# Squares of both texts summed by GpSimd, and the last chunk of a projection placed among the transposes

## The chip, the cores and the metric

The program runs on the 8 cores of one Trainium2 chip. The batch of 16 is split, two examples ("batches", or "texts" with their "audios") to a core, and the cores do not talk to each other. The metric is the device time in microseconds (us) of the slowest core. Each core has TensorE (PE) for matmuls, VectorE (DVE), ScalarE (ACT) and GpSimd (POOL) for the rest, and SyncE (SP) to issue DMAs.

## The reference

Cross attention with layer norms, in float32:

```python
text_p  = einsum('bld,dh->blh', H_l, W_text) + b_text      # 512 rows, 512 -> 512
audio_p = einsum('bsd,dh->bsh', H_a, W_audio) + b_audio    # 512 rows, 384 -> 512
Q = layer_norm(text_p, g1, beta1)
K = layer_norm(audio_p, g2, beta2)
V = audio_p
scores = einsum('blh,bsh->bls', Q, K) / sqrt(512)
alpha = softmax(scores, axis=-1)
H_hyper = einsum('bls,bsh->blh', alpha, V)
H_hyper = einsum('blh,hk->blk', H_hyper, W_out) + b_out
return layer_norm(H_hyper + H_l, g_out, beta_out)
```

## The kernel before

Every float32 operand of a product is cut in two: a high part that TensorE takes in its fast format (`fp32r`) and a low part with the rest. A product is then three matmuls: high x high, high x low, low x high. ScalarE makes most high parts (`normed_hi`, `probs_hi`, `probs_ctx_hi`), VectorE the low parts (`normed_lo`, `probs_lo`, `probs_ctx_lo`), which read the whole, the high part and write the difference.

The projections are kept transposed: 4 chunks (`KH`) of 128 hidden columns on the partitions, 512 rows along the free dimension. `W_text`, `W_audio` and the biases have their means taken out beforehand, so a layer norm needs only the sum of squares over the hidden columns, which lie across partitions and chunks. For that, each chunk is squared (ScalarE, `square`), the four squares are added to one tile (VectorE, `add_square`, with `side.added` counting), and that tile is summed across the partitions. For the audio GpSimd does this with `partition_all_reduce` (L1022). For the text TensorE does it, with a matmul against a matrix of ones into a PSUM bank (`sum_text_squares`, L324), once for each batch. `inverse_deviation` (ScalarE, L519) then takes the logarithm and the exponential of minus half of it, `norm` (VectorE, L782) multiplies the chunk by the result, and the high and low parts follow. `Side` holds what belongs to text and audio: buffers, banks and semaphores.

Every engine runs one list of instructions, written out by hand and in order. Semaphores are counters: `wait_ge` holds the engine, and all that is queued behind, until a counter has the value. TensorE's list: projections of both audios; `wv_product` (the value weights times the output weights); text 0's projection (`project_text0`); text 1's (`project_text1`, one output chunk after the other into banks S[0] to S[3]) with the first sum of squares behind its second chunk; `scores(0, t)` for the four tiles t of 128 rows; the transposes of the attention weights (`transpose_probs0`, 16 blocks of 128 x 128 into S[j]), with the second sum of squares ahead of the fourth row; the products of the attention weights with the audio (`probs_ctx`), the output, and the same for batch 1. A transposed column j goes into S[j], from which VectorE or ScalarE must first have read text 1's chunk j (`add_bias`, `text.biased`). The scores of a tile wait for the normed low parts of text and audio. For each scores tile VectorE finds the maximum and makes a bias of it (`score_max`, L796), and ScalarE then takes the exponential (`exps`, L536). `context_lo0` makes low parts of audio rows, `add_residual` (GpSimd) issues two DMAs that add a row to both texts' residuals.

Of the kernel before, what the change touches and what calls it, by code (L numbers as in the profile page):

```python
# [14 lines left out]
def cross_attention(nc, x_rows, x_cols, ctx_rows, ctx_cols, w_text, w_audio, w_audio_t, w_out, vectors, b_out,  # L15
# [7 lines left out]
    P = 128  # L23
# [14 lines left out]
    def done(b, per_batch, i):  # L38

        return b * per_batch + (i + 1)  # L40
# [5 lines left out]
    with ctx:  # L46
# [3 lines left out]
        def sem(name):  # L50
            return ctx.enter_context(nc.semaphore(name))
# [96 lines left out]
            sem("xT_hi_of_batch1_made"), sem("xT_lo_of_batch1_made"), sem("cT_hi_of_batch1_made"), sem("cT_lo_of_batch1_made"))  # L148
        s_cThi_first = sem("cT_hi_first_chunk_made")
# [21 lines left out]
        audio = Side("audio", cT_in, cT_hi, cT_lo, wa_hi, wa_lo, KD, k_raw_of, k_squares, kT_hi_of, kT_lo_of, 1, G2,  # L171
                     BETA2, (S, R), (S[3], S[3]))

# [69 lines left out]
        def _(pe):  # L243
# [79 lines left out]

            def sum_text_squares(b):  # L324

                pe.wait_ge(text.biased, done(b, KH, KH - 1))
                pe.wait_ge(text.added, done(b, KH - 1, KH - 2))
                nc.tensor.matmul(text.stats[b][:, :], ones[:, :], text.squares[:, 0, :], start=True,  # L328
                                 stop=True).then_inc(text.summed, 1)

            def wv_product(k):
# [37 lines left out]

            def transpose_probs0(t):  # L370

                pe.wait_ge(s_exp, t + 1)
                for j in range(T):
                    if t == 0:
                        pe.wait_ge(text.biased, done(1, KH, j))
                    if t == 0 and j == 3:
                        pe.wait_ge(audio.normed, 2 * KH)
                    transpose_prob(t, j)
# [72 lines left out]
            probs_ctx(0, 1)  # L451
# [28 lines left out]
        def _(act):  # L480
# [34 lines left out]
            def square(side, b, c):  # L515
                act.wait_ge(side.biased, done(b, KH, c))
                nc.scalar.activation(side.squares[:, c, :], side.raw[b][c], ACT.Square).then_inc(side.squared, 1)  # L517

            def inverse_deviation(side, b):  # L519

                sums = audio.squares[:, 1, :] if side is audio else text.stats[b][:, :]
                act.wait_ge(side.summed, done(b, 1, 0))
                if b and side is audio:
                    act.wait_ge(text.biased, 2 * KH)
# [202 lines left out]
        def _(dve):  # L727
# [28 lines left out]
            def add_bias(side, b, c):  # L756

                dve.wait_ge(side.product_made, done(b, KH, c))
                if c == 2 or side is text:
                    dve.wait_ge(side.biased, done(b, KH, c - 1))  # L760
# [5 lines left out]
            def add_biases(side, b, cs=(2, 3)):  # L766
                for c in cs:
                    add_bias(side, b, c)

            def add_squares(side, b, cs=range(1, KH)):  # L770
                for c in cs:
                    add_square(side, b, c)

            def add_square(side, b, c):

                dve.wait_ge(side.squared, done(b, KH, c))
                if c > 1:
                    dve.wait_ge(side.added, done(b, KH - 1, c - 2))
                nc.vector.tensor_tensor(side.squares[:, 0, :], side.squares[:, 0, :], side.squares[:, c, :],  # L779
                                        ALU.add).then_inc(side.added, 1)  # L780
# [163 lines left out]
            add_squares(text, 1, (2,))  # L944
            score_max(0, 1)
            for c in range(2):
                norm(audio, 1, c)
            score_max(0, 2)
            for c in (2, 3):
                norm(audio, 1, c)  # L950
            add_squares(text, 1, (3,))
            normed_lo(audio, 1, 0)
            score_max(0, 3)
            normed_lo(audio, 1, 1)
            normed_lo(audio, 1, 2)
# [47 lines left out]
        def _(pool):  # L1003
# [17 lines left out]

            def sum_audio_squares(b):  # L1022
                pool.wait_ge(audio.added, done(b, KH - 1, KH - 2))
                nc.gpsimd.partition_all_reduce(audio.squares[:, 1, :], audio.squares[:, 0, :], P,  # L1024
                                               bass.bass_isa.ReduceOp.add).then_inc(audio.summed, 1)

# [47 lines left out]

            sum_audio_squares(0)
# [67 lines left out]
```

## Time and profile before

| what | value |
|---|---|
| median of 3 runs | 137.43 us (136.99 to 138.07) |
| time of the profiled execution | 137.13 us |
| its span, slowest core | 134.8 us (133.6 to 134.8 over the cores) |
| PE busy | 127.3 us, 94% of the span, 509 matmuls |
| DVE / ACT / POOL busy | 91.4 / 82.1 / 35.0 us |
| granted TensorE clock, mean of a core | 0.819 to 0.822 of 2.4 GHz |

The profile is one execution on the slowest core, in us from its first instruction. The time is about 2.3 us above the span, for what lies around it. Busy time is a sum over each engine's instructions. Matmuls overlap at their ends, so the distance from one start to the next is what a matmul costs, and the busy time overstates it. "Idle before" is the time in which the engine waited, with what ended it. Names of tiles are those of the buffers, which are reused: `cT_in`, `xT_hi` and `k_last` hold batch 1's audio from its projection on, `q_raw` the text before its high and low parts.

### The profile page before, as it was taken

How to read it: one execution, taken by the hardware profiler on the slowest of the kernel's cores; microseconds unless marked ns; L12 is line 12 of the kernel's file. 1: busy time of each engine (PE TensorE's matmuls, PEld its weight loads, DVE VectorE, ACT ScalarE, POOL GpSimd, SP SyncE). 2: the span in 40 equal slices, each digit the busy share in tenths (PEclk: the TensorE clock that was granted, in tenths of full speed). 3: DMA queues.
4: the chain of work that ended last, by engine and by line, in shares of the span. 5: the costliest groups of instructions: out<-in, count | busy, mean ns of one | idle time of the engine just before them, and what ended most of it. 6: DMA issues, size and time to landing. Idle time of an engine off the chain costs nothing.

```text
span 134.8 us, 1534 instructions; the slowest of 8 cores (133.6 to 134.8 us)
## 1 busy us (share of the span) xinstructions
PE 127.3 (94%) x509; PEld 106.1 (79%) x509; DVE 91.4 (68%) x154; ACT 82.1 (61%) x169; POOL 35.0 (26%) x35
## 2 busy tenths in 40 slices
PE   7899999999999999999999899999999999999930
PEld 7788888888888887888888588888888988888820
DVE  0538974989999368599999869657432583222781
ACT  3569718999996370796275777670674623733460
POOL 2001000089700070003600000100799000683430
PEclk9998888888888888888888888888888888888885
DMA  4999999998499929990000167080002200022224
GB/s 116 196 294 323 298 187 303 359 325 299 119 299 237 300 52 187 194 193 16 0 0 0 35 139 215 5 233 0 0 0 78 78 0 5 0 78 78 78 78 156
DMA packets 8118, 18.71 MB, mean 139 GB/s; under 512 B 944, under 2 KB 1712, under 8 KB 7728
## 3 DMA queue, kind: packets, MB, share of 16 engines
q1 hardware_dynamic: 6336, 13.52, 33.0%
q0 software_dynamic: 1632, 4.98, 17.5%
q10 hardware_dynamic: 144, 0.13, 0.3%
q8 instruction: 4, 0.07, 0.2%
q14 instruction: 2, 0.02, 0.0%
HBM read 14.43 MB, written 2.10 MB: 123 GB/s over the span
## 4 chain that ended last, share of the span: by engine, by line
PE 91%; DMA 3%; ACT 2%; DVE 1%; issue 0%; DVEq 0%; ACTq 0%
PE bank L253 37%; PE bank L279 14%; PE bank L419 12%; PE bank L298 9%; PE bank L345 7%; PE bank L366 3%; DMA k_raw<-in_w_audio 3%; PE bank L474 2%; PE bank L328 2%; PE bank L399 1%; PE bank L318 1%; PE bank L403 1%; PE bank L321 1%; PE bank L400 1%; PE bank L317 1%; ACT wa_hi L487 1%
## 5 line engine op out<-in xcount | busy, mean ns | idle before, releaser
L1024 POOL PARTITION_ALL_REDUCE k_squares<-k_squares x2 | 6.5, 3246 | 29.3 <-DVE k_squares L779 29.3
L538 ACT ACTIVATE probs<-bank,s_bias 128x512 f32<-128x512 f32 x8 | 5.5, 688 | 12.4 <-DVE s_bias L800 12.4
L731 DVE TENSOR_TENSOR cT_lo<-bank,cT_hi 128x512 fp32r<-128x512 f32 x6 | 4.2, 692 | 8.9 <-ACT cT_hi L482 8.9
L419 PE MATMUL bank<-wv_hi,cT_hi 128*128 128x512 f32 x21 | 9.2, 437 | 0.0
L419 PE MATMUL bank<-wv_lo,cT_hi 128*128 128x512 f32 x21 | 9.1, 433 | 0.0
L419 PE MATMUL bank<-wv_hi,cT_lo 128*128 128x512 f32 x21 | 9.1, 433 | 0.0
L798 DVE TENSOR_REDUCE s_max<-bank 128x1 f32<-128x512 f32 x8 | 5.5, 685 | 5.1 <-PE bank L253 5.1
L253 PE MATMUL bank<-pT_hi,c_hi 128*128 128x512 f32 x20 | 8.7, 433 | 0.0
L253 PE MATMUL bank<-pT_lo,c_hi 128*128 128x512 f32 x20 | 8.7, 433 | 0.0
L253 PE MATMUL bank<-pT_hi,c_lo 128*128 128x512 f32 x20 | 8.7, 433 | 0.0
L1067 POOL TENSOR_TENSOR y<-y,cT_in 128x512 f32<-128x512 f32 x4 | 5.1, 1281 | 11.4 <-ACT y L568 11.4
L533 ACT ACTIVATE qT_hi<-q_raw,cols 128x512 fp32r<-128x512 f32 x8 | 5.6, 722 | 3.0 <-DVE q_raw L785 3.0
L785 DVE SCALAR_TENSOR_TENSOR q_raw<-q_raw,cols,bank 128x512 f32<-128x512 f32 x8 | 5.6, 741 | 2.0 <-ACT bank L528 2.0
L253 PE MATMUL bank<-xT_hi,qT_hi 128*128 128x512 f32 x16 | 6.9, 433 | 0.0
L253 PE MATMUL bank<-kT_hi,qT_lo 128*128 128x512 f32 x16 | 6.9, 433 | 0.0
L253 PE MATMUL bank<-kT_lo,qT_hi 128*128 128x512 f32 x16 | 6.9, 433 | 0.0
L253 PE MATMUL bank<-xT_lo,qT_hi 128*128 128x512 f32 x16 | 6.9, 433 | 0.0
L253 PE MATMUL bank<-xT_hi,qT_lo 128*128 128x512 f32 x16 | 6.9, 433 | 0.0
L253 PE MATMUL bank<-kT_hi,qT_hi 128*128 128x512 f32 x16 | 6.9, 433 | 0.0
L1038 POOL DMA_DIRECT2D c_hi<-in_ctx_rows x2 | 1.2, 576 | 20.2 <-PE bank L253 20.2
L1029 POOL TENSOR_TENSOR c_lo<-c_in,c_hi 128x384 fp32r<-128x384 f32 x4 | 3.9, 1002 | 8.3 <-issue 8.3
L779 DVE TENSOR_TENSOR q_squares<-q_squares 128x512 f32<-128x512 f32 x6 | 5.7, 958 | 0.4 <-ACT q_squares L517 0.2
(168 smaller groups left out, 372.6 us busy)
## 6 DMA issues: line engine op xcount, KB each, us to landing
c_in<-in_ctx_rows SPq DMA_DIRECT2D x2, 768.0 KB, 8.7
c_hi<-in_ctx_rows POOLq DMA_DIRECT2D x2, 768.0 KB, 6.5
y<-in_w_out SPq DMA_DIRECT2D x4, 256.0 KB, 7.8
q_raw<-in_w_text SPq DMA_DIRECT2D x4, 256.0 KB, 11.5
xT_in<-in_x_cols SPq DMA_DIRECT2D x4, 256.0 KB, 11.5
probs<-in_x_cols SPq DMA_DIRECT2D x4, 256.0 KB, 12.7
y<-in_x_rows SPq DMA_DIRECT2D x1, 1024.0 KB, 9.6
pT_hi<-in_x_cols POOLq DMA_DIRECT2D x1, 1024.0 KB, 6.4
```

The costliest lines, as they stand in the source:

```text
L253: last = nc.tensor.matmul(psum, l, r, start=(k == 0 and n == 0), stop=(k == chunks - 1 and n == 2))
L279: last = nc.tensor.matmul(audio.banks[b][c][:, :], l, r, start=(k == 0 and n == 0), stop=(k == KD - 1 and n == 2))
L298: last = nc.tensor.matmul(R[c][:, :], l, r, start=(k == 0 and n == 0), stop=(k == KH - 1 and n == 2))
L345: last = nc.tensor.matmul(S[i][:, :], l, r, start=(k == 0 and n == 0), stop=(k == KH - 1 and n == 2))
L419: last = nc.tensor.matmul(R[t][:, :], l, r, start=(k == 0 and n == 0), stop=(k == KD - 1 and n == 2))
L533: nc.scalar.activation(side.hi[b][c], side.raw[b][c], ACT.Identity, bias=cols[:, side.beta, c:c + 1]).then_inc(side.hi_made, 1)
L538: nc.scalar.activation(probs[:, t, :], scores_bank[b][t][:, :], ACT.Exp, scale=SCALE, bias=s_bias[:, t:t + 1], accum_out=p_sum[:, t:t + 1] ...
L779: nc.vector.tensor_tensor(side.squares[:, 0, :], side.squares[:, 0, :], side.squares[:, c, :], ALU.add).then_inc(side.added, 1)
L785: nc.vector.scalar_tensor_tensor(out=side.raw[b][c], in0=side.raw[b][c], scalar=cols[:, side.g, c:c + 1], in1=side.stats[b][:, :], op0=ALU ...
L798: nc.vector.reduce_max(s_max[:, t:t + 1], scores_bank[b][t][:, :], AX.X).then_inc(s_smax, 1)
L1024: nc.gpsimd.partition_all_reduce(audio.squares[:, 1, :], audio.squares[:, 0, :], P, bass.bass_isa.ReduceOp.add).then_inc(audio.summed, 1)
L1067: nc.gpsimd.tensor_tensor(y0[:, t, :], y0[:, t, :], go_row, ALU.mult).then_inc(s_yg, 1)
```

## The change

- TensorE's two sums of the text's squares go. GpSimd's `sum_squares(side, b)` now serves both sides. Its list has text 0's sum, then audio 1's, then the two residual DMAs, then text 1's; before it was the two DMAs and audio 1's.
- Text 0's biases and squares: ScalarE adds two biases instead of three and makes three squares instead of four; VectorE adds two biases instead of one, squares the last chunk and makes the three additions.
- Text 1's fourth chunk keeps nine of its twelve matmuls ahead of the scores. The last three run behind the transposes of rows 0 to 2. Column 3 of all four rows is transposed behind the rest. The bias of that chunk, on VectorE, moves behind the fourth maximum; its square, on ScalarE, behind the first cut of a transposed column; its addition, on VectorE, behind the first `probs_lo`.
- Audio 1's additions on VectorE move ahead of text 0's norms, its `inverse_deviation` on ScalarE ahead of the first exponential, and its norms on VectorE ahead of the first maximum. Its statistics lie in SBUF (`res_parts`) instead of a PSUM bank. `context_lo0`, `normed_hi` and `normed_lo` change places among the maxima and exponentials.

```diff
@@ Side
-                     BETA2, (S, R), (S[3], S[3]))
+                     BETA2, (S, R), (S[3], res_parts))
...
@@ tensor: sum_text_squares goes; the list
             project_text1(1)
-            sum_text_squares(0)
             project_text1(2)
-            project_text1(3)
+            project_text1(3, range(KH - 1))
             for t in range(T):
                 scores(0, t)
             pe.wait_ge(s_ident, 1)
             for t in range(T - 1):
                 transpose_probs0(t)
-            sum_text_squares(1)
+            project_text1(3, (KH - 1,))
             transpose_probs0(T - 1)
+            for t in range(T):
+                transpose_probs0(t, (T - 1,))
...
@@ scalar: inverse_deviation, the list
-                sums = audio.squares[:, 1, :] if side is audio else text.stats[b][:, :]
+                sums = side.squares[:, 1, :]
...
             add_bias(text, 0, 1)
-            add_bias(text, 0, 2)
-            for c in range(KH):
+            for c in range(KD):
                 square(text, 0, c)
             inverse_deviation(text, 0)
...
             add_bias(text, 1, 2)
-            for c in range(KH):
+            inverse_deviation(audio, 1)
+            for c in range(KD):
                 square(text, 1, c)
             exps(0, 0)
-            inverse_deviation(audio, 1)
+            normed_hi(audio, 1, 0)
             exps(0, 1)
-            normed_hi(audio, 1, 0)
+            normed_hi(audio, 1, 1)
             exps(0, 2)
-            normed_hi(audio, 1, 1)
             normed_hi(audio, 1, 2)
             exps(0, 3)
             for j in range(T):
                 probs_hi(0, j)
+                if j == 0:
+                    square(text, 1, KH - 1)
             normed_hi(audio, 1, 3)
+            probs_ctx_hi(0, 0)
             inverse_deviation(text, 1)
-            probs_ctx_hi(0, 0)
...
@@ vector: the list
             normed_lo(audio, 0, 1)
-            add_biases(text, 0, (3,))
-            add_squares(text, 0)
+            add_biases(text, 0)
+            square_last_of_text0()
+            add_square(text, 0, 1)
+            add_square_last_of_text0()
+            add_square(text, 0, 2)
             normed_lo(audio, 0, 2)
             normed_lo(audio, 0, 3)
-            context_lo0(0)
-            context_lo0(1)
+            add_squares(audio, 1)
             for c in range(KD):
                 norm(text, 0, c)
             normed_lo(text, 0, 0)
             norm(text, 0, 3)
             for c in range(1, KH):
                 normed_lo(text, 0, c)
-            add_squares(audio, 1)
-            add_biases(text, 1, (3,))
+            for c in range(KH):
+                norm(audio, 1, c)
             add_squares(text, 1, (1,))
             score_max(0, 0)
+            add_squares(text, 1, (2,))
+            context_lo0(0)
+            score_max(0, 1)
+            normed_lo(audio, 1, 0)
+            normed_lo(audio, 1, 1)
+            context_lo0(1)
+            score_max(0, 2)
+            normed_lo(audio, 1, 2)
             context_lo0(2)
+            score_max(0, 3)
+            add_biases(text, 1, (3,))
             context_lo0(3)
...
             inverse_sums(0)
             for j in range(T):
                 probs_lo(0, j)
+                if j == 0:
+                    add_squares(text, 1, (3,))
...
@@ gpsimd: the list
             finish_residual_row()
+            sum_squares(text, 0)
+            sum_squares(audio, 1)
             add_residual(0)
             add_residual(1)
-            sum_audio_squares(1)
+            sum_squares(text, 1)
             context_hi(1)
```

In the lines left out of VectorE's list, the removed ones are the rest of the old order: `context_lo0(3)`, the text's second addition, `score_max(0, 1)`, two norms of audio 1, `score_max(0, 2)`, two more norms, the text's third addition, `normed_lo(audio, 1, 0)`, `score_max(0, 3)` and two more low parts.

## Rows read from the trace of the kernel before

**Rows 1.** The page's chain that ended last: share of the span by engine.

```profile
PE 91%; DMA 3%; ACT 2%; DVE 1%; issue 0%; DVEq 0%; ACTq 0%
```

**Rows 2.** Timeline of TensorE: start us, us, engine, line, operation, out<-in, count, [idle before].

```profile
60.05 0.43 PE L253 MATMUL bank<-kT_hi,qT_hi 128*128 128x512 f32 x1
...
75.28 0.70 PE L366 MATMUL bank<-ident,probs 128*128 128x128 f32 x4
76.36 0.52 PE L399 MATMUL bank<-pT_hi,c_hi 128*128 128x512 f32 x1 [0.39 <-ACT pT_hi L482]
```

**Rows 3.** The chain in order of time: start us, us, what (merged).

```profile
52.87 1.05 PE bank L328 x2
53.92 18.91 PE bank L253 x72
72.83 1.57 PE bank L366 x12
```

**Rows 4.** Timeline of ScalarE, the first text's biases and logarithm.

```profile
45.82 1.84 ACT L554 ACTIVATE q_raw<-bank,bias_cols 128x512 f32<-128x512 f32 x3 [3.25 <-PE bank L298]
...
53.96 0.66 ACT L525 ACTIVATE bank<-bank,consts 128x512 f32<-128x512 f32 x1 [4.21 <-PE bank L328]
```

**Rows 5.** Timeline of VectorE, the first text's squares and norms.

```profile
48.74 2.28 DVE L779 TENSOR_TENSOR q_squares<-q_squares 128x512 f32<-128x512 f32 x3 [0.21 <-ACT q_squares L517]
...
55.27 2.06 DVE L785 SCALAR_TENSOR_TENSOR q_raw<-q_raw,cols,bank 128x512 f32<-128x512 f32 x3 [1.98 <-ACT bank L528]
```

**Rows 6.** Timeline of GpSimd, all-reduces and a residual DMA.

```profile
30.58 3.39 POOL L1077 PARTITION_ALL_REDUCE res_sum<-res_parts  x1
...
49.77 1.32 POOL L1061 DMA_DIRECT2D y<-res_sum  x1 [13.12 <-DMA res_sum<-in_b_out]
...
62.93 3.24 POOL L1024 PARTITION_ALL_REDUCE k_squares<-k_squares  x1 [10.54 <-DVE k_squares L779]
```

**Rows 7.** Timeline of VectorE, beside the all-reduces.

```profile
30.14 0.74 DVE L736 SCALAR_TENSOR_TENSOR wt_lo<-q_raw,w_mean,wt_hi 128x512 fp32r<-128x512 f32 x1
30.80 2.73 DVE L731 TENSOR_TENSOR xT_lo<-xT_in,xT_hi 128x512 fp32r<-128x512 f32 x1
...
63.41 2.31 DVE L779 TENSOR_TENSOR q_squares<-q_squares 128x512 f32<-128x512 f32 x1
```

**Rows 8.** Timeline of VectorE and ScalarE, during the first scores.

```profile
65.64 0.68 DVE L798 TENSOR_REDUCE s_max<-bank 128x1 f32<-128x512 f32 x1
66.35 0.15 DVE L800 TENSOR_SCALAR s_bias<-s_max 128x1 f32<-128x1 f32 x1
66.43 1.03 DVE L731 TENSOR_TENSOR c_lo<-c_in,c_hi 128x384 fp32r<-128x384 f32 x2
...
66.54 0.69 ACT L538 ACTIVATE probs<-bank,s_bias 128x512 f32<-128x512 f32 x1 [2.37 <-DVE s_bias L800]
67.13 0.19 ACT L538 ACTIVATION_READ_ACCUMULATOR probs<-bank,s_bias 128x1 f32 x1
67.22 0.69 ACT L525 ACTIVATE bank<-k_squares,consts 128x512 f32<-128x512 f32 x1
...
69.57 0.71 ACT L533 ACTIVATE xT_hi<-cT_in,cols 128x512 fp32r<-128x512 f32 x1
```

**Rows 9.** Timeline of ScalarE, VectorE and TensorE, up to the second scores.

```profile
86.61 0.62 ACT L573 ACTIVATE k_squares<-xT_in 128x512 f32<-128x512 f32 x1
...
87.35 1.40 DVE L792 SCALAR_TENSOR_TENSOR qT_lo<-q_raw,cols,qT_hi 128x512 fp32r<-128x512 f32 x2
...
90.63 0.43 PE L253 MATMUL bank<-xT_hi,qT_hi 128*128 128x512 f32 x1
```

**Rows 10.** DMA issues: out<-in, queue, operation, count, KB each, us to landing.

```profile
xT_in<-res_sum POOLq DMA_DIRECT2D x1, 1024.0 KB, 13.4
```

**Rows 11.** Windows: stretch, length, busy us of each engine, granted TensorE clock, DMA share, GB/s.

```profile
76.00:77.00 1.00, 0.64 (x3) 0.57 (x4) 0.75 (x2) 1.00 (x3) 0.00 (x0) 0.81 0.06 6
...
132.00:134.80 2.80, 0.00 (x0) 0.00 (x0) 0.00 (x0) 0.00 (x0) 0.00 (x0) 0.50 0.45 143
```

More of the change, by code:

```diff
@@ L148, in cross_attention @@
             sem("xT_hi_of_batch1_made"), sem("xT_lo_of_batch1_made"), sem("cT_hi_of_batch1_made"), sem("cT_lo_of_batch1_made"))
-        s_cThi_first = sem("cT_hi_first_chunk_made")
+        s_cThi_first, s_squared3 = sem("cT_hi_first_chunk_made"), sem("last_of_text0_squared")
         s_chi, s_clo = [sem(f"c_hi_of_batch{b}_landed") for b in range(BATCHES)], sem("c_lo_made")
@@ L322, in project_text1 @@
                 last.then_inc(text.product_made, 1)
[L324 to L329, printed above, removed]
             def wv_product(k):
@@ L368, in transpose_prob, with transpose_probs0 @@
                     last.then_inc(s_ptr, 1)
-            def transpose_probs0(t):
+            def transpose_probs0(t, js=range(T - 1)):
                 pe.wait_ge(s_exp, t + 1)
-                for j in range(T):
+                for j in js:
                     if t == 0:
                         pe.wait_ge(text.biased, done(1, KH, j))
-                    if t == 0 and j == 3:
-                        pe.wait_ge(audio.normed, 2 * KH)
                     transpose_prob(t, j)
@@ L516, in square @@
                 act.wait_ge(side.biased, done(b, KH, c))
+                if side is text and b == 1 and c == 0:
+                    act.wait_ge(text.summed, 1)
                 nc.scalar.activation(side.squares[:, c, :], side.raw[b][c], ACT.Square).then_inc(side.squared, 1)
             def inverse_deviation(side, b):
-                sums = audio.squares[:, 1, :] if side is audio else text.stats[b][:, :]
+                sums = side.squares[:, 1, :]
                 act.wait_ge(side.summed, done(b, 1, 0))
+                if side is text and b == 0:
+                    act.wait_ge(text.biased, KH)
+                elif side is text:
+                    act.wait_ge(s_exp, KD)
                 if b and side is audio:
-                    act.wait_ge(text.biased, 2 * KH)
+                    act.wait_ge(s_ressum, 1)
                 nc.scalar.activation(side.stats[b][:, :], sums, ACT.Ln, scale=1.0 / H,
@@ L758, in add_bias @@
                 dve.wait_ge(side.product_made, done(b, KH, c))
-                if c == 2 or side is text:
+                if c == 2 or (side is text and b == 1):
                     dve.wait_ge(side.biased, done(b, KH, c - 1))
@@ L768, in add_biases, with square_last_of_text0, add_square_last_of_text0 @@
                     add_bias(side, b, c)
+            def square_last_of_text0():
+                c = KH - 1
+                dve.wait_ge(text.biased, KH)
+                nc.vector.tensor_tensor(text.squares[:, c, :], text.raw[0][c], text.raw[0][c], ALU.mult).then_inc(s_squared3, 1)
+            def add_square_last_of_text0():
+                dve.wait_ge(s_squared3, 1)
+                dve.wait_ge(text.added, 1)
+                nc.vector.tensor_tensor(text.squares[:, 0, :], text.squares[:, 0, :], text.squares[:, KH - 1, :],
+                                        ALU.add).then_inc(text.added, 1)
             def add_squares(side, b, cs=range(1, KH)):
@@ L774, in add_square @@
             def add_square(side, b, c):
-                dve.wait_ge(side.squared, done(b, KH, c))
-                if c > 1:
-                    dve.wait_ge(side.added, done(b, KH - 1, c - 2))
+                if side is text:
+                    dve.wait_ge(text.squared, c + 1 if b == 0 else KD + c + 1)
+                    if c > 1:
+                        dve.wait_ge(text.added, 2 if b == 0 else done(1, KH - 1, c - 2))
+                else:
+                    dve.wait_ge(audio.squared, done(b, KH, c))
+                    if c > 1:
+                        dve.wait_ge(audio.added, done(b, KH - 1, c - 2))
                 nc.vector.tensor_tensor(side.squares[:, 0, :], side.squares[:, 0, :], side.squares[:, c, :],
@@ L937, in _ @@
                 normed_lo(text, 0, c)
-            add_squares(audio, 1)
-            add_biases(text, 1, (3,))
+            for c in range(KH):
+                norm(audio, 1, c)
             add_squares(text, 1, (1,))
             score_max(0, 0)
+            add_squares(text, 1, (2,))
[6 more added lines that the diff above has]
+            normed_lo(audio, 1, 2)
             context_lo0(2)
+            score_max(0, 3)
+            add_biases(text, 1, (3,))
             context_lo0(3)
[L944 to L955, printed above, removed]
             inverse_sums(0)
@@ L1020, in add_square, with sum_squares @@
                                         ALU.add).then_inc(side.added, 1)
[L1022 to L1025, printed above, removed]
+            def sum_squares(side, b):
+                pool.wait_ge(side.added, done(b, KH - 1, KH - 2))
+                nc.gpsimd.partition_all_reduce(side.squares[:, 1, :], side.squares[:, 0, :], P,
+                                               bass.bass_isa.ReduceOp.add).then_inc(side.summed, 1)
             def rest(lo, whole, hi, hi_made, hi_at, made):
@@ L1073, in scale1 @@
                 nc.gpsimd.tensor_tensor(y_scaled[:, t, :], y_of[1][:, t, :], go_row, ALU.mult).then_inc(s_yg1, 1)
-            sum_audio_squares(0)
+            sum_squares(audio, 0)
             pool.wait_ge(s_resparts, KH)
```

## The prediction

> **What bounds the kernel now.** Start with the chain that ended last [rows 1]: 91% of it is TensorE. The timeline of TensorE [rows 2] then shows an engine with work nearly throughout and one hole in the stretch that matters: the first product with the attention weights, at 76.36, waits for ScalarE's cut of a transposed tile. So before the change the other engines only have to be in time. The chain in order of time [rows 3] prices TensorE's work: a sum of squares through the ones matrix is 1.05 us (52.87; the second one, at 74.40, is the same), 72 products take 18.91 us, 0.263 each, and 12 transposes 1.57, 0.131 each. Last come the timelines of ScalarE, VectorE and GpSimd [rows 4 to 8], read for one question: how much time do they have in hand when TensorE is moved forward?
>
> **What TensorE gains.** Two sums leave: 2 x 1.05 = 2.10 us. Three products (0.79) move from ahead of the scores to between the transposes, and the 16 transposes are only reordered. If the rest kept up, the first scores could start at 60.05 - 1.05 - 0.79 = 58.21. They need the first normed low part of the text by then.
>
> **Text 0's statistics.** Before, ScalarE's logarithm starts at 53.96 [rows 4] and VectorE's norms at 55.27, 1.31 later [rows 5]. After:
> - ScalarE makes two bias additions, at 45.82 and 46.42, ending at 47.07 [rows 4]. VectorE adds the other two (nearest rows: 0.66 to the next start, 0.74 long), until 48.5.
> - Then VectorE has four operations on squares instead of three. The three took 2.28 us, 0.76 each, and ended at 51.02 [rows 5]; four at 0.73 (the first two wait for less) end near 51.5. The added square itself costs little, since ScalarE makes one less beside it.
> - GpSimd's all-reduce, 3.25 to 3.39 us [rows 6], starts 0.09 later, at 51.6. It takes the place of a 1.05 us sum on TensorE.
>
> Here the trace has a trap [rows 6, 7]. A VectorE operation with two SBUF inputs takes about 0.7 us. The one that started at 30.80, inside the all-reduce of 30.58, took 2.73, and the one at 63.41, inside that of 62.93, took 2.31. With their own 0.70 taken off the ends, they were let go 2.25 and 2.09 us after the all-reduce began. The first of these all-reduces started while VectorE's operation of 30.14 still ran (to 30.88); release came 1.95 after that end.
>
> Behind the last addition VectorE runs two low parts of audio 0, both with two SBUF inputs. The first runs 51.4 to 52.16, the all-reduce gets its data then, and the second is held to 52.16 + 1.95 = 54.11. The engine is free for the next at 54.77 (0.66 later). There stand audio 1's three additions, moved here from behind the text: with another 2.28 they end near 57.05 and give up the engine at 56.97. The all-reduce ends at 55.0 to 55.3, so logarithm and exponential allow the norm at 56.4 to 56.7. VectorE is later: norm at 56.97, 1.70 behind before.
>
> **The first scores.** Three norms at 0.66 bring VectorE to the first low part at 58.95. GpSimd's all-reduce for audio 1 now starts at 57.15 and holds two-input operations for 2.1, to 59.25. So that part ends at 59.99 and TensorE starts at 60.06: the whole 1.84 is idle. The second low part (one more norm between) ends at 61.31, where TensorE wants it at 60.85. The first scores tile ends near 63.74 instead of 63.20.
>
> The Trainium skill ("SBUF — State Buffer", section "Who interferes with whom") says that a VectorE instruction with two SBUF inputs and a GpSimd instruction that reads SBUF exclude each other, and that the later one blocks until the first is finished. The rows agree that it blocks, but they release it 2.1 to 2.25 us after the start, more than a microsecond before the recorded end. With the whole 3.25 held, two holds would cost 1.15 more each.
>
> **The scores on VectorE and ScalarE.** Two things follow the low parts. The audio's logarithm now stands on ScalarE behind the text's bias additions, and the last of those waits for the low part that ends at 61.98; with 0.60 and 1.31 behind it, audio 1's norms start at 63.93. Four of them (0.66) and one addition (0.60) put the first maximum at 67.17; before it was at 65.64 [rows 8].
>
> From there the new orders of VectorE and ScalarE close a ring, which the old ones do not. VectorE's maximum of tile 2 stands behind the low part of audio chunk 1, that waits for ScalarE's high part, which stands behind the exponential of tile 1, which waits for the maximum of tile 1. One turn from [rows 8]: maximum and bias to the start of the exponential 0.90 (65.64 to 66.54), exponential to the next instruction 0.68 (66.54 to 67.22), high part 0.71, handover 0.04, low part 0.66, context rest 0.47: 3.46 us. A scores tile on TensorE is 12 x 0.263 = 3.15, so the ring is the slower one even if it started on time. First to second maximum: 0.71 + 0.08 + 0.60 + 0.47 = 1.86. Fourth maximum: 67.17 + 1.86 + 2 x 3.46 = 75.95. Its exponential starts at 76.85 and ends 0.78 later (0.59 and the 0.19 of the accumulator read), at 77.63; TensorE follows 0.15 behind, at 77.78. Before, that transpose started at 75.28 [rows 2]: **2.50 us late**. TensorE's work up to there (73.2 + nine transposes 1.18 + three products 0.79 = 75.2) is a cover that is 2.6 us short.
>
> **Behind it.** From this transpose to the first weight product is 1.08 us before and after: the fourth column's four transposes (0.52) fit within it, since their bias addition follows the fourth maximum directly. But a square (0.52 spacing on ScalarE) now stands ahead of the second cut, while cuts came 0.50 apart and TensorE took 0.61 for its first pair. That leaves a wait of about 0.42. Sum: 2.50 + 0.42 = 2.92.
>
> What I cost at nothing: text 1's statistics come later too (all-reduce from about 80), but before, VectorE was done with the low parts soon after 88 and TensorE asked for them from 90.63 [rows 9]; the forecast puts them near 91.5 against 95.9 for the last one's need. The two residual DMAs wait behind two all-reduces, from 49.77 [rows 6] to about 60.4 and 62. Their landing takes up to 13.4 us [rows 10], so 75.6, and the first reader stood at 86.61 [rows 9]. Without that cover, each microsecond late would show as one.
>
> From 93.5 on TensorE has its old work in its old order, so nothing is won back. The profiled execution, span and edges, took 137.13 us (0.30 under the median of 137.43): 137.13 + 2.92 = **140.1 us**.
>
> **Rivals.**
> - *No real hold.* The all-reduce and VectorE share better than in the two rows, for instance because the all-reduce gives way. Then the norm waits for the statistics, 56.26, and the low part is not held: 1.0 less, 139.1 us. Against it: both rows agree. Chance 0.20.
> - *Text chain in time.* The all-reduce hands over much sooner than its recorded end, and text 0 starts its norms at 55.27. Then 2.0 comes off (1.70 and the 0.30 of the second hold) and the ring alone costs 0.9: 138.1 us. For it: spans on GpSimd are rough. Chance 0.13.
> - *Faster: TensorE stays the bound.* The fourth maximum would have to start by about 71.0, as soon as its scores are there. Then the first weight product comes at 70.82 + 1.97 + 0.39, a wait for the bias addition to 73.8, four transposes: 74.35 instead of 76.36, and the time is 135.1 us. This asks VectorE for 4.9 us that I see no source for; it decides at the point where the ring costs under 2 us. Chance 0.05.
> - *Worse.* With holds of a whole all-reduce, the rule cited above, the time is 140.1 + 2 x 1.15 = 142.4; the two measured ones are let go sooner. A second way up is the clock. The hole at 76 left the granted clock at 0.81 of 2.4 GHz, but with TensorE at rest behind the last products it stands at 0.50, the level of 1.2 GHz [rows 11]. A hole of 2.5 us before the fourth row of transposes could touch it; each microsecond of work there would cost 0.6 more (0.81 over 0.50). Together 0.07.
>
> **The numbers.** My forecast has 0.55: 139.5 to 141.1. The upper end is two holds of 2.25 and an all-reduce that gets its data one operation (0.66) later. With the case of no hold that is 0.75; reaching down to 138.3 takes in part of the third case. Range 138.3 to 141.1. About 1% is what a measurement of this kernel can tell from no change: that is 138.5 upward. Slower by over 1%: the forecast, no hold for the most part, and worse, 0.80; within 1%: 0.15; faster: 0.05.
>
> **What the next profile would show.** Right: TensorE idle ahead of its first scores, waiting for the text's low part; VectorE's second low part of audio 0 some 2.7 us long; maxima of tiles 1 to 3 about 3.5 us apart, with VectorE idle before the low parts of audio chunks 1 and 2; and two to three microseconds without a matmul ahead of the fourth row of transposes. Wrong: maxima 3.15 us apart, each right behind its scores. Wrong by half: text norms at 55.3 with the ring in place. I would also be wrong if the products behind 93 ran closer than before, for instance at a higher granted clock.

## The result and the profile after

The changed kernel takes 141.5 us (median of 4 runs, 140.91 to 141.56) where the kernel before takes 137.53 (4 runs, 136.99 to 138.07): ratio 1.028, 95% interval 1.023 to 1.033. It is slower, as forecast, and 0.4 us above the upper end of the range. The times here and below leave out executions in which a die was held at a lower granted clock than in the other executions of the kernel.

| what | before | after |
|---|---|---|
| profiled execution | 137.13 us | 141.49 us |
| its span, slowest core (all cores) | 134.8 (133.6 to 134.8) | 139.3 (137.5 to 139.3) |
| PE busy, matmuls | 127.3 (94%), 509 | 127.1 (91%), 505 |
| DVE / ACT / POOL busy | 91.4 / 82.1 / 35.0 | 94.1 / 81.0 / 42.1 |
| granted clock, mean of a core | 0.819 to 0.822 | 0.812 to 0.820 |

The page's chain that ended last, after. In [rows 1] it was TensorE nearly throughout; now a quarter of it is VectorE and ScalarE.

```profile
PE 67%; DVE 15%; ACT 9%; issue 3%; DMA 2%; DVEq 0%; ACTq 0%
```

Timelines of TensorE and ScalarE on core 1, the slowest, after. Its products start at 5.41, those of the core shown before at 5.97, so 0.56 is added to its times wherever they are compared with those of before.

```profile
5.41 1.17 PE L279 MATMUL bank<-cT_hi,wa_hi 128*128 128x512 f32 x4 [0.49 <-ACT wa_hi L482]
...
59.46 0.52 PE L253 MATMUL bank<-kT_hi,qT_hi 128*128 128x512 f32 x1 [1.66 <-DVE qT_lo L809]
...
77.20 1.14 PE L359 MATMUL bank<-ident,probs 128*128 128x128 f32 x7 [2.06 <-ACT probs L536]
78.33 0.52 PE L390 MATMUL bank<-pT_hi,c_hi 128*128 128x512 f32 x1
79.24 0.80 PE L390 MATMUL bank<-pT_hi,c_hi 128*128 128x512 f32 x1
...
83.23 0.43 PE L253 MATMUL bank<-pT_hi,c_hi 128*128 128x512 f32 x1
...
94.26 0.43 PE L253 MATMUL bank<-xT_hi,qT_hi 128*128 128x512 f32 x1
...
135.50 0.37 ACTq L722 DMA_DIRECT2D out_rows<-xT_in  x1
```

The same points before (core 6), beside [rows 2, 9]:

```profile
5.97 1.16 PE L279 MATMUL bank<-cT_hi,wa_hi 128*128 128x512 f32 x4 [0.40 <-ACT wa_hi L490]
...
79.60 0.43 PE L253 MATMUL bank<-pT_hi,c_hi 128*128 128x512 f32 x1
...
131.87 0.37 ACTq L723 DMA_DIRECT2D out_rows<-xT_in  x1
```

These points cut the span into stages:

| stage, us | before, core 6 | after, core 1 | after, other seven |
|---|---|---|---|
| up to the first product | 5.97 | 5.41 | 5.28 to 5.64 |
| to the first weight product | 70.39 | 72.92 | 72.91 to 73.47 |
| the first twelve weight products | 3.24 | 4.90 | 3.65 to 3.66 |
| to the second scores | 11.03 | 11.03 | 11.02 to 11.03 |
| to the issue of the last store | 41.24 | 41.24 | 41.23 to 41.25 |
| last store, to the end | 2.93 | 3.80 | 2.82 to 3.98 |

So the 4.36 us between the two profiled executions are -0.56 (an earlier start), +2.53, +1.66, +0.87 (the last store) and -0.14 outside the span. Nothing comes back between the weight products and the last store.

VectorE and GpSimd on core 1, after:

```profile
50.85 3.39 DVE L809 SCALAR_TENSOR_TENSOR kT_lo<-k_raw,cols,kT_hi 128x512 fp32r<-128x512 f32 x2
54.16 2.27 DVE L796 TENSOR_TENSOR k_squares<-k_squares 128x512 f32<-128x512 f32 x3
56.35 2.06 DVE L802 SCALAR_TENSOR_TENSOR q_raw<-q_raw,cols,bank 128x512 f32<-128x512 f32 x3
58.33 0.99 DVE L809 SCALAR_TENSOR_TENSOR qT_lo<-q_raw,cols,qT_hi 128x512 fp32r<-128x512 f32 x1
...
66.64 0.68 DVE L815 TENSOR_REDUCE s_max<-bank 128x1 f32<-128x512 f32 x1
...
68.52 0.69 DVE L815 TENSOR_REDUCE s_max<-bank 128x1 f32<-128x512 f32 x1
...
70.86 0.75 DVE L809 SCALAR_TENSOR_TENSOR xT_lo<-cT_in,cols,xT_hi 128x512 fp32r<-128x512 f32 x1 [0.80 <-ACT xT_hi L531]
...
71.99 0.68 DVE L815 TENSOR_REDUCE s_max<-bank 128x1 f32<-128x512 f32 x1
...
74.32 0.75 DVE L809 SCALAR_TENSOR_TENSOR xT_lo<-cT_in,cols,xT_hi 128x512 fp32r<-128x512 f32 x1 [1.46 <-ACT xT_hi L531]
...
75.46 0.68 DVE L815 TENSOR_REDUCE s_max<-bank 128x1 f32<-128x512 f32 x1
```

```profile
51.03 3.67 POOL L1043 PARTITION_ALL_REDUCE q_squares<-q_squares  x1 [14.96 <-DVE q_squares L796]
56.53 3.23 POOL L1043 PARTITION_ALL_REDUCE k_squares<-k_squares  x1 [1.83 <-DVE k_squares L796]
```

The pair of low parts beside text 0's all-reduce takes 3.39 us instead of the 1.40 that two take where no all-reduce runs [rows 9]. The last three maxima lie 3.47 apart, and VectorE idles for ScalarE's high part ahead of two low parts. The fourth row of transposes then waits 2.06.

Last, the windows behind that wait, first on core 1, then on core 4 (length, busy us of each engine, granted TensorE clock, DMA share, GB/s):

```profile
78.00:79.00 1.00, 1.00 (x5) 0.40 (x3) 0.78 (x2) 1.00 (x3) 0.00 (x0) 0.81 0.89 242
79.00:80.00 1.00, 0.87 (x3) 0.67 (x3) 1.00 (x2) 1.00 (x3) 0.40 (x1) 0.53 0.51 64
80.00:81.00 1.00, 1.00 (x4) 0.81 (x3) 1.00 (x3) 0.78 (x2) 1.00 (x1) 0.50 0.38 131
81.00:82.00 1.00, 1.00 (x4) 0.72 (x4) 1.00 (x2) 0.00 (x0) 1.00 (x1) 0.50 1.02 307
82.00:83.00 1.00, 1.00 (x5) 0.82 (x4) 0.39 (x1) 0.00 (x0) 0.84 (x1) 0.65 0.78 246
83.00:84.00 1.00, 1.00 (x5) 0.84 (x4) 0.00 (x0) 0.56 (x2) 0.00 (x0) 0.81 0.16 55
```

```profile
62.00:64.00 2.00, 2.00 (x6) 1.54 (x6) 0.58 (x2) 1.97 (x4) 0.66 (x1) 0.50 1.11 188
78.00:80.00 2.00, 1.87 (x10) 1.10 (x8) 1.43 (x3) 2.00 (x5) 0.04 (x1) 0.81 0.68 184
80.00:82.00 2.00, 2.00 (x9) 1.64 (x8) 2.00 (x4) 1.12 (x3) 2.00 (x1) 0.81 1.10 121
```

Core 1 ran its weight products at 0.50 (the level of 1.2 GHz), core 4 at 0.81. That is the 1.24 us by which core 1's stage of 4.90 exceeds the 3.66 of the seven others. Those seven had lost the clock earlier, between 60 and 66 us, behind the pause ahead of the first scores. There the ring and not TensorE set the time: from the first scores to the fourth row of transposes it is 17.73 to 17.74 us on all eight cores, whether the clock fell between or not. With their scores later, the seven waited only 1.05 to 1.25 ahead of the fourth row.

### The profile page after: what moved, and what is told of

It reads as the page before. It is cut to its first block, busy times and chain, and to the rows that moved or that the text cites. A ratio compares the mean times of both kernels' runs of the same rounds, so it can differ in the third digit from the quotient of the medians.

```text
span 139.3 us, 1529 instructions; the slowest of 8 cores (137.5 to 139.3 us)
## 1 busy us (share of the span) xinstructions
PE 127.1 (91%) x505; PEld 104.9 (75%) x505; DVE 94.1 (68%) x156; ACT 81.0 (58%) x167; POOL 42.1 (30%) x37
## 4 chain that ended last, share of the span: by engine, by line
PE 67%; DVE 15%; ACT 9%; issue 3%; DMA 2%; DVEq 0%; ACTq 0%
PE bank L253 20%; PE bank L279 13%; PE bank L410 12%; PE bank L298 8%; PE bank L338 7%; DVE kT_lo L809 2%; DMA k_raw<-in_w_audio 2%; ACT q_raw L552 2%; PE bank L359 2%; DVE s_max L815 2%; PE bank L466 2%; ACT probs L536 2%; DVE cT_in L802 1%; DVE k_squares L796 1%; DVE q_raw L802 1%
## 5 line engine op out<-in xcount | busy, mean ns | idle before, releaser
L1043 POOL PARTITION_ALL_REDUCE q_squares<-q_squares x2 | 6.9, 3449 | 32.3 <-DVE q_squares L796 32.3
L359 PE MATMUL bank<-ident,probs 128*128 128x128 f32 x32 | 5.0, 308 | 2.1 <-ACT probs L536 2.1
L359 PEld LDWEIGHTS bank<-ident,probs 128*128 128x128 f32 x32 | 4.2, 155 | 3.2 <-ACT probs L536 2.9
```

The lines of the kernel that those rows point to most:

```text
L359: last = nc.tensor.transpose(S[j][:, t * P:(t + 1) * P], probs[:, t, j * P:(j + 1) * P], ident[:, :])
L1043: nc.gpsimd.partition_all_reduce(side.squares[:, 1, :], side.squares[:, 0, :], P, bass.bass_isa.ReduceOp.add).then_inc(side.summed, 1)
```

## The experiments

They ran on two chips that granted the cores a clock near full (1.00, 2.4 GHz) where the runs of the result had 0.81; so a time is set beside other runs of these chips only, and the stages of the profiles carry more than the totals. The kernel before took 125.65 to 127.05 there (6 runs, median 126.2); it has no profile at that clock. The theory was the prediction's, with the granted clock as its missing term. The rivals were that the pause costs its own length only, and that the moved chunk or one loss counted twice explains the time.

| kernel | us, median (range, runs) |
|---|---|
| e_after, e_after2 | 132.6 (131.25 to 132.85, 5), 132.5 (131.45 to 132.66, 3) |
| e_fill_second, e_fill_second2 | 131.4 (130.88 to 131.87, 5), 131.0 (130.33 to 131.88, 4) |
| e_fill_first, e_fill_both | 133.0 (131.95 to 133.1, 3), 131.2 (130.86 to 131.71, 4) |
| e_no_ring, e_no_ring_fill | 129.3 (128.09 to 129.53, 3), 128.9 (127.84 to 129.48, 3) |
| e_sum0_pe, e_sum0_pe_no_ring | 130.1 (128.94 to 130.8, 5), 127.2 (125.99 to 127.5, 4) |
| e_chunk_back, e_lo_early | 132.0 (130.99 to 132.87, 7), 133.1 (132.29 to 133.71, 4) |
| e_cand, e_cand2 | 127.0 (126.34 to 127.18, 5), 126.1 (125.83 to 126.5, 3) |
| e_before_late, e_before_late_fill | 131.4 (130.87 to 131.99, 4), 130.3 (1) |

**The changed kernel near full clock.** No edit.

> The changed kernel itself, as the mark for the other three on the same chip. Where the granted clock of the chip is about 0.81, as in the profiles of before and after, 140.5 to 141.5 us. Where it is near full, as in the first four experiments, the theory of the ring (maxima 3.46 apart, wherever TensorE stands) gives 131 to 133 us against 127 of the kernel before there: VectorE, ScalarE and GpSimd keep their own pace while TensorE's work shrinks, so the loss grows to 4 to 6 us. The rival that the loss is a fixed share of TensorE's time gives 130.5.

It loses more here: ratio 1.050 (1.037 to 1.063). Every other engine kept its pace and TensorE alone got faster, so the waits grew: 4.6 to 5.4 us ahead of the first scores, 2.0 to 2.2 ahead of the fourth row.

**Filling the pauses.**

```diff
             project_text1(3, range(KH - 1))
+            pe.wait_ge(text.biased, KH)
+            fill(5)        # e_fill_first, e_fill_both
 ...
             project_text1(3, (KH - 1,))
+            fill(7)        # e_fill_both; 5 in e_fill_second
+# fill: n times nc.tensor.matmul(R[0][:, :], wt_hi[:, 0, 0:P], xT1_hi[:, 0, :], start=True, stop=True)
```

> The changed kernel with five extra products (0.263 us each, 1.31 in all, into a bank that is free then; their result is not used) on TensorE ahead of its first scores, where it stands idle 1.66 us. Theory of the clock: the granted clock no longer falls to 0.50 behind the first scores on any core; the second pause, ahead of the fourth row of transposes, grows to some 2 us on every core, and the clock falls behind it there instead, on more cores than one: 141.3 to 141.9 us, no faster than the changed kernel. Rival (the slow products behind the transposes come from the transfers or VectorE's reads beside them, and the pause is not the cause): clock and times of every stage as in the changed kernel, 141.5.

> The same with five extra products in the first pause and seven (1.84 us) in the second, ahead of the fourth row of transposes, where the slowest core stood idle 2.06 us. Theory of the clock: no core falls to 0.50 before the last product; the products behind the transposes come 0.263 apart again, and 1.2 to 1.4 us go: 140.1 to 140.5 us. Rival: the slow products stay, 141.5 us.

> The changed kernel with five extra products (into R[0], whose scores have been read) behind the last chunk, in the pause ahead of the fourth row's transposes; the result is not changed. If the part of the loss that the sum did not hold is the granted clock of the products behind that pause (ten of them at 0.50 on core 1, 1.36 us), this one is 0.9 to 1.8 us faster than e_after, the granted clock does not fall behind the fourth row's transposes, and maxima and transposes stand where they stood. If the pause alone is the loss, or the lower clock is only a mark of it, the two are within 0.3 us. If the extra products delay the transposes, it is up to 0.7 us slower.

> The changed kernel on this job's chip, as the mark for e_fill_second2: 140.5 to 141.5 where the clock is about 0.81, 131 to 133 where it is near full.

> The changed kernel with five extra products in the pause ahead of the fourth row. If the clock is the missing term, 0.9 to 1.4 us faster than e_after2, 139.3 to 140.3 where the clock is about 0.81 (there cores whose pause is only 1.0 to 1.2 us lose up to 0.3 by the fill). If the pause alone is the loss, within 0.3 us of e_after2.

The absolute times expected of the first two supposed a clock of 0.81. Five products ahead of the first scores left 3.5 to 4.3 us of that pause; the clock fell behind it on all eight cores all the same, and the time is no better (133.0). What the clock costs at that place is therefore not tested. The fill ahead of the fourth row took 1.2 and 1.5 us off the changed kernel in two pairs, one on each chip, and 1.8 off e_fill_first, which ran beside e_fill_both. Windows behind the fourth row's wait, e_after (core 7), then e_fill_second (core 6, its row 1.7 later):

```profile
75.00:76.00 1.00, 1.00 (x6) 1.00 (x7) 0.40 (x3) 0.66 (x2) 0.00 (x0) 0.61 1.10 166
76.00:77.00 1.00, 1.00 (x5) 0.68 (x4) 1.00 (x2) 1.00 (x3) 0.00 (x0) 0.50 1.30 104
77.00:78.00 1.00, 1.00 (x3) 0.86 (x3) 1.00 (x3) 1.00 (x3) 0.64 (x1) 0.50 0.70 74
```

```profile
77.00:78.00 1.00, 0.88 (x8) 0.67 (x6) 0.40 (x2) 0.95 (x2) 0.00 (x0) 1.00 0.99 78
78.00:79.00 1.00, 0.79 (x3) 0.35 (x3) 1.00 (x3) 1.00 (x3) 0.00 (x0) 1.00 0.90 135
79.00:80.00 1.00, 1.00 (x5) 0.60 (x5) 1.00 (x2) 1.00 (x3) 0.93 (x1) 1.00 1.02 330
```

The first twelve weight products take 3.55 to 5.02 us on the 16 cores of e_after and e_after2 (median 4.58) and 3.37 to 3.40 on the 16 with the fill, where the clock stays: 1.19 us.

**The pause by itself**, in the kernel before:

```diff
+            dve.wait_ge(s_smm, T)
+            for i in range(4):
+                nc.vector.reduce_max(spare[:, i:i + 1], scores_bank[0][3][:, :], AX.X)
             score_max(0, 3)
 ...
             sum_text_squares(1)
+            for _ in range(9):        # e_before_late_fill only
+                nc.tensor.matmul(R[0][:, :], wt_hi[:, 0, 0:P], xT1_hi[:, 0, :], start=True, stop=True)
             transpose_probs0(T - 1)
```

> The kernel before with nothing of the change: VectorE takes four more maxima of the fourth score tile, into a spare column, ahead of the fourth maximum (4 x 0.68 = 2.7 us), so that the fourth exponential comes late and TensorE stands over 2 us ahead of the fourth row of transposes. If the pause costs the clock, the granted clock falls to 0.50 behind it on most cores, and the kernel is slower than before by the lateness and 1.2 to 1.4 us more: 3.5 to 4.2 us. If the pause costs its own length only, 2.3 to 2.8 us, and the clock stays.

> The same with nine extra products (into R[0], whose scores have been read) in that pause; the fourth row comes as late as in e_before_late. If the pause costs the clock, this one is 1.0 to 1.4 us faster than e_before_late, and the granted clock does not fall there. If it costs its own length only, the two are within 0.3 us; if the extra products delay the transposes, it is up to 0.5 us slower.

Timeline of TensorE and one window behind it, e_before_late (core 1), then e_before_late_fill (core 1):

```profile
72.52 0.67 PE L367 MATMUL bank<-ident,probs 128*128 128x128 f32 x4 [3.13 <-ACT probs L539]
...
74.00:75.00 1.00, 1.00 (x3) 0.76 (x3) 1.00 (x3) 1.00 (x3) 0.00 (x0) 0.50 0.34 45
```

```profile
71.89 0.66 PE L367 MATMUL bank<-ident,probs 128*128 128x128 f32 x4 [1.06 <-ACT probs L541]
...
74.00:75.00 1.00, 1.00 (x6) 0.74 (x6) 1.00 (x3) 1.00 (x3) 0.00 (x0) 1.00 1.02 238
```

The row comes equally late in both. From the first weight product to the second scores e_before_late takes 13.29 to 14.79 us on its eight cores (median 13.8), e_before_late_fill 12.38 to 12.43 on cores 0 to 3 (cores 4 to 7 had 0.81 from 77 us on): 0.9 to 2.4, median 1.4, from the clock alone. The totals do not price it: e_before_late is 5.2 us above the kernel before, more than either theory gave, but its last stores took 3.1 to 4.4 us to land, and the time of e_before_late_fill rests on one run.

**The ring.**

```diff
             normed_hi(audio, 1, 0)
-            exps(0, 1)
             normed_hi(audio, 1, 1)
+            exps(0, 1)
+            normed_hi(audio, 1, 2)
             exps(0, 2)
-            normed_hi(audio, 1, 2)
             exps(0, 3)
```

> The changed kernel with ScalarE's high parts of audio chunks 1 and 2 one place earlier, ahead of the exponentials of tiles 1 and 2, so that no maximum waits behind an exponential through them. Theory of the ring: VectorE's idle time before those low parts goes, the fourth maximum comes 2.4 us earlier and right behind its scores, and the pause ahead of the fourth row of transposes nearly goes. With a steady clock that is 137.7 us; the fall of the clock behind the first scores, which the ring hid, now shows and costs up to 1.3: 137.7 to 139.2. Rival (the late start of the first text's norms alone is the loss, and the maxima are late because VectorE is full): no gain over 0.5, 141.

> Both: the earlier high parts, and five extra products in the first pause to keep the clock. Theory of ring and clock together: 137.5 to 138.0 us, about 0.6 over the kernel before, what is left of the late text norms. If the clock is not the cause of the rest, the same as without the extra products.

The maxima of e_no_ring, core 4:

```profile
65.99 0.68 DVE L815 TENSOR_REDUCE s_max<-bank 128x1 f32<-128x512 f32 x1
67.87 0.69 DVE L815 TENSOR_REDUCE s_max<-bank 128x1 f32<-128x512 f32 x1
70.45 0.68 DVE L815 TENSOR_REDUCE s_max<-bank 128x1 f32<-128x512 f32 x1
72.37 0.69 DVE L815 TENSOR_REDUCE s_max<-bank 128x1 f32<-128x512 f32 x1
```

They are 1.88, 2.58 and 1.92 apart; with the ring, e_fill_first beside it had them at 65.28, 67.16, 70.62 and 74.09, the turn again 3.46. The wait ahead of the fourth row fell from 2.2 us to at most 0.7, and the time by 3.3 against e_after (3.7 against e_fill_first). Not all of the 3.3 is the ring's own: from the first scores to the first weight product it is 16.4 to 16.9 us instead of 18.8 to 19.2, about 2.4, and the first twelve weight products take 3.4 instead of 4.3 (medians), because the clock no longer falls behind the fourth row. The ring is shown. The extra products of e_no_ring_fill, ahead of the first scores, changed nothing clear (128.9, ranges that overlap); they too left 3.5 to 4.3 us of that pause, and the clock fell behind it with them and without.

**Text 0's sum back on TensorE.** The ones product between text tiles 1 and 2, as before; its GpSimd sum is left out; nothing else moves. The second kernel adds the diff of e_no_ring.

```diff
             project_text1(1)
+            sum_text_squares0()
             project_text1(2)
 ...
-            sum_squares(text, 0)
             sum_squares(audio, 1)
```

> The changed kernel with one part undone: text 0's squares are summed by the matmul with ones again, between the products of text tiles 1 and 2, as before; text 1's sum stays on GpSimd, and all orders stay. If text 0's all-reduce (with the VectorE work held and the second all-reduce queued behind it) makes the ring start late, this one is 1.5 to 2.5 us faster than e_after where the clock is about 0.81, 2 to 4 us where it is near full; audio 1's first maximum comes 1.9 us sooner. If the ring's own turns of 3.46 us set the fourth row whatever starts it, or text 1's sum and the moved chunk are the loss, it is within 0.5 us of e_after. If TensorE's added sum is what counts, it is 1 us slower.

> Both causes taken away and nothing else: text 0's sum back on TensorE (as in e_sum0_pe) and ScalarE's high parts of audio chunks 0 and 1 ahead of the second exponential (as in e_no_ring). If they add, it is 2.4 us below e_no_ring and 3.4 us below e_sum0_pe: 126.5 to 127.5 where the clock is near full, as e_cand (127.0), which then owes nothing to its other orders; 136.3 to 137 where it is 0.81. If they are one loss counted twice, it stays within 1 us of the better of the two (128.5 to 129.5).

TensorE's wait ahead of the first scores, e_sum0_pe (core 2; total us, times, longest), against 4.6 to 5.4 on the cores of e_after:

```profile
PE bank L253 <- DVE qT_lo L817: 0.9, 2, 0.5
```

Undoing the one part gives 2.5 us back, undoing the ring alone 3.3, both together 5.4 (5.3 against e_after2, which ran on the same chip). So they are two losses that nearly add, and leave 1.0 us of the 6.4 that e_after lies above the kernel before. No run separates what makes up this rest.

**The hold and the moved chunk.**

```diff
             normed_lo(audio, 0, 1)
+            normed_lo(audio, 0, 2)         # e_lo_early: from behind the squares
+            normed_lo(audio, 0, 3)
             add_biases(text, 0)
 ...
-            project_text1(3, range(KH - 1))
+            project_text1(3)               # e_chunk_back; the last three products leave the transposes
```

> The changed kernel with the low parts of audio 0's chunks 2 and 3 ahead of text 0's biases on VectorE, so that neither lies under text 0's all-reduce; audio 1's additions then do, and they too read two operands from SBUF. If the all-reduce holds whatever such operation comes next for some 2 us, the hold only changes its victim and text 0's sum starts up to 1.3 us later: within 0.6 us of e_after to 1.3 us slower where the clock is near full, 0.6 us faster where it is 0.81 and text 0's products come later. If only the low part is held, it is 1.4 to 2 us faster.

> The changed kernel with the moved chunk undone on TensorE: all twelve products of text 1's fourth tile ahead of the first scores; the fourth column of transposes stays last. If late statistics and the ring set the fourth row, the 0.7 us of products lie in the pause ahead of the first scores at their old place and in the pause ahead of the fourth row at the new one, both covered: within 0.5 us of e_after (131.3 to 133.0 where the clock is near full). If the moved chunk is what TensorE gains, it is 0.7 us slower; if the move itself costs the time (transposes split, last bias late), it is 0.7 us or more faster.

Timeline of VectorE, e_lo_early (core 6):

```profile
51.47 4.13 DVE L796 TENSOR_TENSOR k_squares<-k_squares 128x512 f32<-128x512 f32 x3
```

Free of the all-reduce, three additions take 2.27 (core 1 after, at 54.16). So the hold (1.86 us) fell on what came next, and the time did not fall (133.1). Putting the chunk back lengthened the wait ahead of the fourth row from 2.2 to 2.9 us and changed the time by -0.6, with ranges that overlap: the move gains nothing while that row waits for ScalarE.

**Versions meant to beat both.** Text 0 as before, both orders freed, text 1's sum on GpSimd:

```diff
             transpose_probs0(0)
+            project_text1(3, (KH - 1,))
             transpose_probs0(1) ... (T - 1)
 ...
 # VectorE, e_cand:  max 2, low parts 1 and 2 of audio 1, context rest 3, max 3, last bias
 # VectorE, e_cand2: max 2, context rest 3, max 3, last bias, low parts 1 and 2 of audio 1
```

> A version that is meant to beat both: text 0's squares, biases and sum as before (ScalarE, ones matmul); audio 1's all-reduce not behind another; ScalarE takes the high parts of audio chunks 0 and 1 ahead of the second tile's exponential, so that no turn waits for another; the last three products of the last chunk between the first and the second row of transposes; text 1's sum on GpSimd. If late statistics and the ring are the whole loss, it is 1 to 1.5 us faster than before (135.5 to 136.5 where the clock is about 0.81) and 4.5 to 6 us faster than e_after. If TensorE's saved sum is worth nothing because the fourth exponential still comes late, it is within 0.5 us of before. If the granted clock falls behind a pause ahead of the transposes, it is 0.5 to 1.5 us slower than before.

> e_cand with one order changed: on VectorE the low parts of audio 1's chunks 1 and 2 come behind the fourth maximum and the last bias, not ahead of them. In e_cand, where the clock was full, 1.41 us of low parts stood between the third and the fourth maximum and TensorE stood 1.80 us ahead of the fourth row's transposes. If that pause is VectorE's order, it shrinks to 0.4 to 0.6 and the kernel is 1.0 to 1.4 us faster than e_cand (near 125.8 where e_cand had 127.0, within 0.5 of before). If the pause is hidden behind what follows, it is within 0.3 us of e_cand. Where the clock is about 0.81 the scores come slower, the order hardly matters, and both theories give 135.5 to 136.5.

e_cand missed the gain that was hoped for: it is 1.007 times the kernel before (1.0025 to 1.0114), it waits 1.80 us ahead of the fourth row, and the clock fell behind that wait on three of its eight cores. e_cand2's wait there shrank to 0.5 us, the clock did not fall behind it, and its time is 0.9 lower (on the other of the two chips): 126.1 beside 125.65 and 126.79 of the kernel before: level. Whether it wins at a clock of 0.81, where TensorE counts for more, was not measured on a chip that grants that throughout.

## Why the forecast was right and where it was wrong

- **What bounds, and what TensorE gains.** Right: the bound left TensorE, and what it saved went into its waits (1.66 us ahead of the first scores, 1.84 forecast).
- **Text 0's statistics.** Right to 0.1: all-reduce at 51.59 (51.6 forecast), norm at 56.91 (56.97). This rules out *No real hold* and *Text chain in time*; e_lo_early shows the hold once more on another operation.
- **The first scores.** Right: 60.02 against 60.06.
- **The scores on VectorE and ScalarE.** Right: a turn of 3.47 against 3.46, the fourth maximum at 76.02 against 75.95, the fourth row at 77.76 against 77.78. e_no_ring confirms the mechanism, and *TensorE stays the bound* falls with it.
- **Behind it.** Right on seven cores: their weight products take 3.66 instead of 3.24, the 0.42 forecast for the square ahead of the second cut. From the first product to the end of this stage they are 2.9 to 3.5 longer than core 6 before (2.92 forecast). Their spans of 137.5 to 138.5 with the 2.19 outside make 139.7 to 140.7.
- **The cover and the rest.** Right: 11.03 and 41.24 us are what they were.
- **The step that failed** is the second half of *Worse*: that the pause ahead of the fourth row "could touch" the clock. It got a share of 0.07 together with something else, a price per microsecond and no length, and stayed out of the sum. On core 1 it came, and cost 1.24 us on that core. The fill experiments give 1.19 for such a pause in this kernel near full clock, and the pair in the kernel before shows it without the change; at 0.81 it is read from the trace of core 1 alone. The time is that of the slowest of eight cores, so one core was enough. Without the fall core 0, with 138.5, would have been the slowest, and this execution 140.7, inside the range.
- **Not foreseen:** the other seven cores lost the clock behind the pause ahead of the first scores, for which the prediction has a length (1.84) and no clock. It cost them nothing there, and it is why only core 1 shows the two to three microseconds without a matmul ahead of the fourth row that the prediction gave as a sign.
- **Left out as well:** the start and the last store were taken as before. On core 1 they were 0.56 shorter and 0.87 longer, so 2.92 + 1.24 + 0.03 - 0.56 + 0.87 - 0.14 = 4.36, where 0.03 is what the stage up to the first weight product took beyond the 2.50. Start, store and edges come to 0.17 together, so that they nearly cancel is luck; without them core 1 would give 141.3, still above the range by the clock alone. The store is not shown to be an effect of the change:

The last store of the profiled execution (queue, count, KB, us to landing), after on core 1, then before on core 6:

```profile
out_rows<-xT_in ACTq DMA_DIRECT2D x1, 128.0 KB, 3.5
```

```profile
out_rows<-xT_in ACTq DMA_DIRECT2D x1, 128.0 KB, 2.5
```

Over the eight cores it took 2.4 to 2.5 us before, 2.4 to 3.6 after and 2.4 to 3.1 in e_after, the same kernel; in e_before_late, which has nothing of the change, it took 3.1 to 4.4. What makes it vary stays open. So does the weight of the clock and of the store in the median: the unprofiled runs have no timeline.

## What to carry to other kernels

Follow a loop of waits through the in-order queues before judging which engine sets the time: a ring of VectorE and ScalarE costs its turn for every tile, whatever TensorE saves, and exchanging one pair of instructions for each turn opens it. When an edit leaves the bound engine waiting, price the products behind the wait at both clock levels and for the slowest core, and put that into the sum or the range. Look for work to put into that wait.

## What the runs showed of the hardware

- The granted clock fell behind pauses of TensorE of 2.06 us (core 1, at 0.81) and, near full clock, on all eight cores of each profile behind pauses of 2.0 to 3.1 (e_after, e_after2, e_before_late). Behind 0.4 to 1.25 ahead of the fourth row it did not fall. It stayed at 0.50 for some three microseconds on most cores, and for six to seven on others (73 to 79 us on core 4 of e_after2). A pause's length alone does not tell: after 1.66 to 1.68 us ahead of the first scores it fell on seven cores (core 4 at 62 to 64, above) and not on core 1; behind 1.80 ahead of the fourth row it fell on three cores of eight in e_cand, and behind 1.8 ahead of the first transposes on none of the sixteen of e_before_late and e_before_late_fill.
- A fall can be free, and in the profile after it went with a shorter wait later: the seven cores that lost the clock early delivered their scores later, waited less ahead of the fourth row, kept the clock there and ended sooner than the one that had not lost it. That is one execution, and near full clock it does not hold: all sixteen cores of e_after and e_after2 lost the clock at both places.
- A change to the off-path engines cost more where the clock was faster: 2.8% at 0.81, 5.0% near full clock.
- A `partition_all_reduce` of 128x512 on GpSimd held back VectorE operations with two SBUF inputs, whichever stood next: two low parts took 3.39 us instead of 1.40, three additions 4.13 instead of 2.27. Moving the low parts away gained nothing (133.1 against 132.6 and 132.5).
